# A sorted expert layer: later transpositions and products down, deeper buffers, one copy per transposed tile

### Which function is being tuned?

```python
def _L2_ffn_ref(x, router_w, w1, v1, w2, bias):
    # E = 8 experts, F = 352, TOP_K = 2
    xt = x.reshape(B * S, d)
    scores = jax.nn.softmax(xt @ router_w, axis=-1)
    expert_weights, expert_idx = jax.lax.top_k(scores, TOP_K)
    h = jax.nn.gelu(jnp.einsum('td,edf->tef', xt, w1), approximate=False) * jnp.einsum('td,edf->tef', xt, v1)
    y = jnp.einsum('tef,efd->ted', h, w2)
    yk = jnp.take_along_axis(y, expert_idx[:, :, None], axis=1)
    out = jnp.sum(expert_weights[:, :, None] * yk, axis=1) + bias
    return out.reshape(B, S, d)
...
x = x + jnp.tanh(g_ffn[2]) * _L2_ffn_ref(_layernorm(x, axis=-1), L2_ffn_router_w, L2_ffn_w1, L2_ffn_v1, L2_ffn_w2, L2_ffn_bias)
```

### What does the change do?

`flip` runs two rounds behind `up` instead of one, `down` four rounds instead of two, and rows are transposed three rounds ahead instead of two. The buffers become deeper to match: 10 fetched tiles instead of 8, 8 results instead of 4, fetches 8 instead of 6 tiles ahead, `xsT` and `hvT` 4 deep, `hv` 3 deep. The hidden tile is padded from 352 to 384 columns by one memset, so that each of its three transpositions is 128 wide; the transposed tile then fills one bank and ScalarE copies it whole. VectorE no longer copies a part of it.

```diff
@@ -610,7 +610,8 @@
     E, F, FP, K, NJ = 8, 352, 384, 2, 3
     NT = T * K // P + E - 1
     NTP = 40
-    FETCH, SEND, AHEAD, ROUTED = 8, 4, 6, 2
+    FETCH, SEND, AHEAD, ROUTED = 10, 8, 8, 2
+    TURN, FLIP, DOWN = 3, 2, 4
     with ExitStack() as whole, c.phase():
         def sem(n):
             return c.sem(f"{name}_{n}")
@@ -959,17 +960,16 @@
                         for n in range(ROUTED):
                             fetch(n)
 
-            xsT = sb("xsT", [P, 2, P])
-            gl, hv, hvT = sb("gl", [P, 2, F]), sb("hv", [P, 2, F]), sb("hvT", [P, 2, FP])
+            xsT = sb("xsT", [P, 4, P])
+            gl, hv, hvT = sb("gl", [P, 2, F]), sb("hv", [P, 3, FP]), sb("hvT", [P, 4, FP])
             ys = sb("ys", [P, SEND, D])
             HP, VP, HT = (ctx.enter_context(nc.psum_tensor(f"{name}_{n}", [P, 2, 512], F32))
                           for n in ("HP", "VP", "HT"))
             XT, YP = (ctx.enter_context(nc.psum_tensor(f"{name}_{n}", [P, 512], F32)) for n in ("XT", "YP"))
-            (rows_turned, xs_ready, h_ready, v_ready, gelued, multiplied, flipped, wide_kept, rest_kept, y_ready,
-             y_kept) = (sem(n) for n in ("rows_turned", "xs_ready", "h_ready", "v_ready", "gelued", "multiplied",
-                                         "flipped", "wide_kept", "rest_kept", "y_ready", "y_kept"))
+            (rows_turned, xs_ready, h_ready, v_ready, gelued, multiplied, flipped, h_kept, y_ready, y_kept, padded) = (
+                sem(n) for n in ("rows_turned", "xs_ready", "h_ready", "v_ready", "gelued", "multiplied", "flipped",
+                                 "h_kept", "y_ready", "y_kept", "padded"))
             rows_out = [sem(f"rows_out{i}") for i in range(SEND)]
-            REST = F - 2 * P
             yg, acc = sb("yg", [P, B, K, QT, D]), sb("acc", [P, TILES, D])
             fetched = [sem(f"fetched{b}") for b in range(B)]
             scaled, summed, back, x_updated = sem("scaled"), sem("summed"), sem("back"), sem("x_updated")
@@ -1019,53 +1019,52 @@
                         pe.wait_ge(xs_ready, n + 1)
                         if n >= 2:
                             pe.wait_ge(gelued, n - 1)
-                        nc.tensor.matmul(HP[:, n % 2, 0:F], xsT[:, n % 2, :], W1[:, bass.ds(at, F)], start=True,
+                        nc.tensor.matmul(HP[:, n % 2, 0:F], xsT[:, n % 4, :], W1[:, bass.ds(at, F)], start=True,
                                          stop=True).then_inc(h_ready, 1)
                         if n >= 2:
                             pe.wait_ge(multiplied, n - 1)
-                        nc.tensor.matmul(VP[:, n % 2, 0:F], xsT[:, n % 2, :], V1[:, bass.ds(at, F)], start=True,
+                        nc.tensor.matmul(VP[:, n % 2, 0:F], xsT[:, n % 4, :], V1[:, bass.ds(at, F)], start=True,
                                          stop=True).then_inc(v_ready, 1)
 
                     def flip(n):
                         pe.wait_ge(multiplied, n + 1)
-                        if n:
-                            pe.wait_ge(wide_kept, n)
-                            pe.wait_ge(rest_kept, n)
+                        if n >= 2:
+                            pe.wait_ge(h_kept, n - 1)
                         for j in range(NJ):
-                            f = wide(j)
-                            mm = nc.tensor.transpose(HT[0:f, j // 2, j % 2 * P:(j % 2 + 1) * P],
-                                                     hv[:, n % 2, j * P:j * P + f], c.ident[:, :])
+                            mm = nc.tensor.transpose(HT[:, n % 2, j * P:(j + 1) * P],
+                                                     hv[:, n % 3, j * P:(j + 1) * P], c.ident[:, :])
                         mm.then_inc(flipped, 1)
 
                     def down(n, at):
-                        pe.wait_ge(wide_kept, n + 1)
-                        pe.wait_ge(rest_kept, n + 1)
+                        pe.wait_ge(h_kept, n + 1)
                         if n:
                             pe.wait_ge(y_kept, n)
                         for j in range(NJ):
                             f = wide(j)
-                            mm = nc.tensor.matmul(YP[:, 0:D], hvT[0:f, n % 2, j * P:(j + 1) * P],
+                            mm = nc.tensor.matmul(YP[:, 0:D], hvT[0:f, n % 4, j * P:(j + 1) * P],
                                                   W2[0:f, bass.ds(at + j * P, P)], start=j == 0, stop=j == NJ - 1)
                         mm.then_inc(y_ready, 1)
 
-                    turn(0)
-                    turn(1)
+                    for n in range(TURN):
+                        turn(n)
                     pe.wait_ge(w_loaded, 48)
+                    pe.wait_ge(padded, 1)
                     at = {}
                     for n in range(NT):
                         at[n] = pe.value_load(column[0:1, n:n + 1], min_val=0, max_val=(E - 1) * FP)
                         up(n, at[n])
-                        if n:
-                            flip(n - 1)
-                        if n + 2 < NT:
-                            turn(n + 2)
-                        if n >= 2:
-                            down(n - 2, at.pop(n - 2))
-                    flip(NT - 1)
-                    down(NT - 2, at.pop(NT - 2))
-                    down(NT - 1, at.pop(NT - 1))
-                    pe.wait_ge(wide_kept, NT)
-                    pe.wait_ge(rest_kept, NT)
+                        if n >= FLIP:
+                            flip(n - FLIP)
+                        if n + TURN < NT:
+                            turn(n + TURN)
+                        if n >= DOWN:
+                            down(n - DOWN, at.pop(n - DOWN))
+                    for n in range(NT, NT + FLIP):
+                        flip(n - FLIP)
+                        down(n - DOWN, at.pop(n - DOWN))
+                    for n in range(NT + FLIP, NT + DOWN):
+                        down(n - DOWN, at.pop(n - DOWN))
+                    pe.wait_ge(y_kept, NT)
 
                     def unread(count):
                         for i in range(count):
@@ -1084,35 +1083,25 @@
 
                 @block.vector
                 def _(dve):
-                    def rest(n):
-                        dve.wait_ge(flipped, n + 1)
-                        if n >= 2:
-                            dve.wait_ge(y_ready, n - 1)
-                        nc.vector.tensor_copy(hvT[0:REST, n % 2, 2 * P:], HT[0:REST, 1, 0:P])\
-                            .then_inc(rest_kept, 1)
-
                     def keep(n):
                         dve.wait_ge(y_ready, n + 1)
                         if n >= SEND:
                             dve.wait_ge(rows_out[n % SEND], 16 * (n // SEND))
                         nc.vector.tensor_copy(ys[:, n % SEND, :], YP[:, 0:D]).then_inc(y_kept, 1)
 
+                    nc.vector.memset(hv[:, :, F:FP], 0.0).then_inc(padded, 1)
                     dve.wait_ge(bias_made, 1)
                     nc.vector.tensor_scalar(c.xT[:, :], c.xT[:, :], bias[:, 1:2], None, ALU.add).then_inc(raised, 1)
-                    for n in range(NT):
-                        dve.wait_ge(gelued, n + 1)
-                        dve.wait_ge(v_ready, n + 1)
-                        if n >= 2:
-                            dve.wait_ge(flipped, n - 1)
-                        nc.vector.tensor_tensor(hv[:, n % 2, :], gl[:, n % 2, :], VP[:, n % 2, 0:F],
-                                                ALU.mult).then_inc(multiplied, 1)
-                        if n:
-                            rest(n - 1)
-                        if n >= 2:
-                            keep(n - 2)
-                    rest(NT - 1)
-                    keep(NT - 2)
-                    keep(NT - 1)
+                    for n in range(NT + DOWN):
+                        if n < NT:
+                            dve.wait_ge(gelued, n + 1)
+                            dve.wait_ge(v_ready, n + 1)
+                            if n >= 3:
+                                dve.wait_ge(flipped, n - 2)
+                            nc.vector.tensor_tensor(hv[:, n % 3, 0:F], gl[:, n % 2, :], VP[:, n % 2, 0:F],
+                                                    ALU.mult).then_inc(multiplied, 1)
+                        if n >= DOWN:
+                            keep(n - DOWN)
 
                     def add_up(b):
                         dve.wait_ge(fetched[b], 16 * K)
@@ -1140,28 +1129,28 @@
                 def _(act):
                     def keep_rows(n):
                         act.wait_ge(rows_turned, n + 1)
-                        if n >= 2:
-                            act.wait_ge(v_ready, n - 1)
-                        nc.scalar.copy(xsT[:, n % 2, :], XT[:, 0:P]).then_inc(xs_ready, 1)
-
-                    def wide_part(n):
+                        if n >= 4:
+                            act.wait_ge(v_ready, n - 3)
+                        nc.scalar.copy(xsT[:, n % 4, :], XT[:, 0:P]).then_inc(xs_ready, 1)
+
+                    def keep_h(n):
                         act.wait_ge(flipped, n + 1)
```

(32 more changed lines are left out.)

### What does the profiler show before the change?

The page is one execution under the profiler, slowest core; times in us unless marked ns, Lnnn a source line. Parts: engine busy times, 40 slices in busy tenths (PEclk is TensorE's granted clock), DMA queues, the critical chain, the costliest instruction groups (busy, mean ns, idle before and its releaser), DMA issues. The chain is left out here.

```text
span 1458.2 us, 19935 instructions
## 1 busy us (share of the span) xinstructions
PE 1304.4 (89%) x7055; PEld 566.9 (39%) x7055; DVE 827.6 (57%) x1364; ACT 700.0 (48%) x1216; POOL 515.1 (35%) x486
## 2 busy tenths in 40 slices
PE   5879789759997899999999999999976998887998
PEld 2214332238962333333333333333334774323443
DVE  3767767363336666656665666566445434633654
ACT  4454535542225666656665666566432434453222
POOL 1012201146621644444544554455414771320000
PEclk9999899879999999999999999999997999897999
DMA  9500300349522000000000000000042124000520
GB/s 258 225 1 12 107 15 1 122 161 386 217 106 64 1 1 1 1 0 2 0 1 0 1 1 1 1 1 0 1 157 61 52 54 130 1 1 1 118 73 14
DMA packets 40109, 85.75 MB, mean 59 GB/s; under 512 B 7582, under 2 KB 23070, under 8 KB 39262
## 3 DMA queue, kind: packets, MB, share of 16 engines
q1 hardware_dynamic: 28044, 70.44, 14.7%
q0 software_dynamic: 4544, 9.32, 2.3%
q10 hardware_dynamic: 7424, 4.72, 1.1%
HBM read 76.56 MB, written 11.04 MB: 60 GB/s over the span
## 5 line engine op out<-in xcount | busy, mean ns | idle before, releaser
L2660 ACT ACTIVATE a_prob<-a_TP 128x512 f32<-128x512 f32 x256 | 138.9, 594 | 123.4 <-PE a_TP L2431 121.7
L2795 DVE TENSOR_REDUCE a_lat<-a_SP 128x2 f32<-128x1024 f32 x128 | 155.8, 1217 | 62.4 <-PE a_SP L2395 62.3
L2923 POOL TENSOR_TENSOR a_acc<-a_prob 128x512 f32<-128x512 f32 x64 | 79.9, 1270 | 232.3 <-ACT a_prob L2660 232.3
L2427 PE MATMUL a_TP<-a_qn,a_kn 64*128 64x512 f32 x512 | 147.4, 641 | 2.6 <-ACT a_prob L2660 2.6
L2443 PE MATMUL a_MS<-a_prob,a_V 128*64 128x512 f32 x512 | 122.7, 599 | 0.2 <-ACT a_prob L2660 0.2
L3478 DVE TENSOR_REDUCE a_nm<-a_A 128x8 bf16<-128x616 f32 x84 | 66.8, 795 | 37.0 <-PE a_A L3161 37.0
L2932 POOL TENSOR_TENSOR a_acc<-a_acc,a_prob 128x512 f32<-128x512 f32 x64 | 79.8, 1267 | 18.4 <-ACT a_prob L2660 18.4
L2427 PEld LDWEIGHTS a_TP<-a_qn,a_kn 64*128 64x128 f32 x512 | 40.3, 184 | 104.3 <-issue 75.3
L2927 POOL TENSOR_TENSOR a_acc<-a_acc,a_prob 77x512 f32<-77x512 f32 x64 | 80.4, 1275 | 0.0
L3692 POOL TENSOR_TENSOR a_on<-a_osb,a_rden 128x512 f32<-128x512 f32 x9 | 11.5, 1281 | 161.6 <-ACT a_osb L3361 161.6
L2431 PE MATMUL a_TP<-a_negm,onesb 64*128 64x512 bf16 (+1 forms) x320 | 64.8, 378 | 0.0
(11 more groups left out here) (553 smaller groups left out, 2847.2 us busy)
## 6 DMA issues: line engine op xcount, KB each, us to landing
ring_w<-in_F_w SPq DMA_DIRECT2D x64, 512.0 KB, 9.0
f_wide<-weight_rows SPq DMA_DIRECT2D x24, 256.0 KB, 5.4
a_maskT<-in_maskT SPq DMA_DIRECT2D x1, 2304.0 KB
a_biasT<-in_biasT SPq DMA_DIRECT2D x1, 2304.0 KB
f_b<-in_F_b SPq DMA_DIRECT2D x1, 2048.0 KB, 8.1
token_rows<-f_xtok ACTq DMA_DIRECT2D x8, 256.0 KB, 7.7
a_biasQ<-in_biasQ SPq DMA_DIRECT2D x3, 616.0 KB, 5.3
ring_w<-expert_rows SPq DMA_DIRECT2D x4, 384.0 KB, 6.3
```

The costliest lines, as they stand in the source:

```text
L2427: nc.tensor.matmul(TP[0:n, h, :], keys(h), qn[half(h), r % 4, :], start=True, stop=False)
L2660: nc.scalar.activation(prob[0:n, 2 * k + h, :], TP[0:n, h, :], ACT.Exp, bias=rowneg[0:n, b:b + 1] if k == 0 else 0.0).then_inc(p_ready, 1)
L2795: nc.vector.tensor_reduce(lat[:, g % 2, 2 * u:2 * u + 2], SP[:, :, :], AX.X, ALU.max, negate=True).then_inc(s_used, 1)
L2923: nc.gpsimd.tensor_tensor(acc[:, h, :], prob[:, 2 + h, :], prob[:, 4 + h, :], ALU.add).then_inc(added, 1)
```

### How fast was the old version?

| | before |
|---|---|
| time, median of 3 runs | 1464.85 us (1463.76 to 1469.18) |
| time of the profiled execution | 1460.0 us |
| its span in the trace | 1458.2 us |
| PE busy | 1304.4 us (89%) |
| DVE busy | 827.6 us (57%) |
| ACT busy | 700.0 us (48%) |
| POOL busy | 515.1 us (35%) |
| mean granted TensorE clock | 0.961 |

### Faster or slower?

About level: a run takes 0.33% more time than it did.

The changed kernel took 1471.79 us (median of 34 runs), the kernel before 1466.70 us (median of 34 runs): a ratio of 1.0033, 95% interval 1.0019 to 1.0046. It is slower by about a third of a per cent: 4.8 us by the ratio, 5.1 by the medians. The profiled execution took 1466.4 us (span 1463.9).

What follows compares the result with a forecast made beforehand. The prediction took GpSimd's fetches and sends, 1.28 us each, to bound the loop. Balancing the effects at its ends as 1 us gained, it counted 1464.85 - 1 = 1463.9 us, range 1460 to 1468.

Steps and rivals of the forecast that it cites:

- GpSimd sets the pace of the loop: Tile loop: each fetch or send costs GpSimd 1.28 us, 2.57 us a tile, against 2.29 us a round on TensorE.
- The first round starts about 2 us later, harmless, since GpSimd is busy with fetches then: Loop start: third row transposition now precedes the first products up, its rows landing at 1114.98; about 2 us later, no loss.
- The last fetch comes two sends (2.6 us) sooner: Loop end: last fetch 2.6 us earlier than 1195.75, which helps TensorE's last rounds.
- TensorE gets ahead, starves for rows at GpSimd's pace: Rival, last seven rounds: lower clock, 4.6 us each instead of 2.6, adding 14 us, 1479 us; slower by over 0.5%: 0.06.
- Two more products down remain in the tail: Loop end: two more products down, each waiting for the copy of the one before; no size of its own given.
- the balance: Net of the effects at the loop's ends: 1 us gained, at most 2.
- Deeper buffers spare TensorE a few stalls, but GpSimd's stream stays: Tile loop: deeper buffers remove a few TensorE stalls, while GpSimd's stream of fetches and sends stays; no size given.
- the wrong sign: Whole kernel: forecast 1 us faster; within 0.5% had chance 0.88, faster or slower by over 0.5% 0.06 each.

### Why was the prediction wrong?

The main cause of the loss is that the rows are transposed three rounds ahead instead of two. With that alone put back to two, the stretch of the tile loop (from GpSimd's third fetch to its last send) took 98.58 us, as the kernel before (98.56), against 102.66 with the change; the kernel took 1.0008 times the kernel before (0.9987 to 1.0029), against 1.0033 (1.0019 to 1.0046). The interval of the total is too wide to show 4 us by itself; the stretch carries the attribution, from one profiled execution of each kernel. What speaks for its steadiness is that kernels with the same start or the same end agree: the first send of the two changed kernels that start two ahead comes at 14.53 and 14.44 us, and the time from last fetch to last products up in the two that end two ahead is 7.20 and 7.19. The first sends of the three changed kernels that start three ahead, with the gap left as it is, lie at 16.15 to 16.53.

All times below are in us from GpSimd's third fetch; the last column is the stretch.

| kernel | first products up | first send | last fetch | last fetch to last products up | from there to last send | last send |
|---|---|---|---|---|---|---|
| before | 1.14 | 10.58 | 83.88 | 8.79 | 5.89 | 98.56 |
| the change | 4.25 | 16.45 | 84.45 | 9.38 | 8.83 | 102.66 |
| the change, two rounds ahead | 1.24 | 14.53 | 82.54 | 7.20 | 8.84 | 98.58 |
| the change, unread products in the gap | 4.32 | 14.67 | 82.68 | 9.66 | 8.83 | 101.17 |
| before, three rounds ahead | 4.18 | 11.77 | 85.06 | 9.38 | 5.90 | 100.34 |
| the change, last results in other banks | 4.23 | 16.53 | 84.67 | 9.44 | 8.25 | 102.36 |
| the change, two ahead, from round 8 three | 1.25 | 14.44 | 82.82 | 9.39 | 8.83 | 101.04 |
| the change, three ahead, from round 9 two | 4.26 | 16.15 | 84.16 | 7.19 | 8.84 | 100.19 |

Point by point:

- That GpSimd sets the pace of the loop, at 0.98 + 0.30 = 1.28 us for each fetch or send, was right. From first send to last fetch every kernel with the change's buffers took 68.0 to 68.4 us, whatever else was altered. This is why a wait ahead of the first send is never made up.
- "The first round starts about 2 us later, harmless, since GpSimd is busy with fetches then": this step failed. The first products up came 3.1 us later, and after the idle time TensorE's granted clock was 0.50 for 6.8 us. The first send came 3.4 us after GpSimd was free for it, and in these 3.4 us GpSimd stood idle. With unread products in the gap the clock stayed at 1.00 and 1.8 of these 3.4 us went; 1.6 stayed with the late start alone. The early start alone did not clear the wait either: with rows two rounds ahead the clock fell all the same, and 1.45 us stayed. The Trainium skill (TensorE: Matmul & The Clock Gate, Part 1) says that an idle array drops to 1.2 GHz; the trace agrees, with a first matmul pair of 1.54 us in place of 0.85.
- "The last fetch comes two sends (2.6 us) sooner": it came 0.6 us later (84.45 against 83.88). The gain from fetching eight tiles ahead instead of six was there (84.45 less 3.4 would be 81.1), and the wait of 3.4 us ate it.
- Not seen at all: transposing three rounds ahead asks for a tile's rows one round of TensorE sooner. GpSimd gives a tile every 2.57 us and TensorE uses one every 2.29, so the lead of the fetches shrinks by 0.28 us a round. In the changed kernel it runs out near the end: the transpositions of tiles 34, 35 and 36 start 3.0, 3.0 and 3.6 us after their fetches start, and the trace has 2.5 to 3.6 us from such an issue to the landing of its rows. With two rounds ahead it does not run out: the transposition of the last tile starts 4.15 us after its fetch, and the rounds stay at 2.29 to 2.30 us until the 36th. From the last fetch to the last products up pass 9.4 to 9.7 us in all five kernels that look three rounds ahead at the end, 7.2 in both changed kernels that look two ahead: 2.2 us more, about a round of 2.29. (The kernel before also looks two ahead and has 8.79, since its TensorE had fallen behind in the stalls told below.) This part of the loss needs no fall of the clock, which the prediction had made the condition of its rival, "TensorE gets ahead, starves for rows at GpSimd's pace": the starving came, at 2.2 us and not 14.
- The two add up. With the change started three ahead and ended two ahead the stretch is 100.19, 1.6 above two ahead throughout; started two and ended three it is 101.04, 2.5 above; 1.6 + 2.5 = 4.1, the whole loss.
- The tail was mis-sized. "Two more products down remain in the tail" was named, but the balance was still put at a gain of 1 us. They cost 2.9 us (8.83 against 5.89). Giving the last results other banks, so that fewer products wait for a copy, brought back only 0.6 of it; the last three intervals between sends were then GpSimd's own 1.28 us. The rest was not taken apart further.
- "Deeper buffers spare TensorE a few stalls, but GpSimd's stream stays", that is, worth nothing: the stalls were there, and sparing them was probably worth something at the end. Three rounds of the kernel before (2.49, 4.36 and 4.06 us against 2.29), held up by result buffers that were not yet free and then by the lower clock, are gone. With two rounds ahead the rest of the change nets nothing, 98.58 against 98.56: the last fetch comes 1.3 us sooner and the last products up 1.6 us closer behind it (8.79 to 7.20), and the tail is 2.9 us longer. That the 1.6 us come from the deeper result buffers is argued, for these were not changed alone.
- The absolute time: 1464.85 us, from which the forecast was counted, was the median of three runs; over 34 runs the kernel before takes 1466.70. That is 1.9 of the 7.9 us between 1463.9 and 1471.79; the wrong sign is the rest.

Left open is how often the clock falls at the start over many executions, for each kernel was profiled once. It fell in six of the eight executions; it stayed up only where unread products filled the gap and in the one of the kernel before. So the 98.56 us of the kernel before hold no fall, and the 98.58 us with rows two rounds ahead do. Without it, the latter might be up to 1.45 us shorter (an estimate, from the wait that was left before its first send). Whether two rounds ahead with other depths would be faster than the kernel before was not tried, and neither was the single wide copy alone. The stretch holds 4.1 of the 4.8 us; the remaining 0.7 was not looked into and is less than the interval of the ratio leaves open (2.8 to 6.7 us).

### What carries over to other kernels?

Looking further ahead in an in-order stream is not free even where buffers are deep enough: every round of lead asks its producer for data one round sooner, and where the producer sets the pace the consumer can finish up to that much later behind the last delivery (here 2.2 us for a round of 2.29). Before a warm-up step is moved ahead of the first real work, look up when its data lands: here the wait of one transposition delayed the first result, and with it the engine that could not make up time. Count prologue, steady state and drain apart, as times from one common event; here one subtraction (last fetch to last products up) separated kernels that the total time could not.

### What did the runs show of the hardware?

- TensorE's clock fell to the lower level also without a gap as long as 2.73 us. With rows two rounds ahead its idle times ahead of the first two transpositions and the first products up were 1.58, 0.45 and 0.79 us. The granted clock was 1.00 at 1119 to 1120 us and 0.50 from about 1120.2 to 1127.0, so the second pair of products up took 1.53 us. The kernel before, with 1.16, 0.45 and 0.68 us at the same places, kept the upper level in its profiled execution.
- A fetch by indirect DMA is recorded on GpSimd as done well before its rows can be used. The third fetch ends at 1112.25 + 1.54 = 1113.79 us, and the transposition that waits for it starts at 1115.43, 1.6 us later. The Trainium skill (Perfetto Trace Analysis, DMA Instruction — SWDGE (GPSIMD)) says that the recorded end is that of writing the descriptors, not of moving the data, which agrees.
